# First query feature in PSUM and both value products in one buffer, in the attention core of a four-layer kernel

### What does this kernel compute?

```python
def _L1_attn_ref(x, w_qkvw, w_out):
    H = 16; G = 4; DIM = 128; HD = DIM // H // G        # HD = 2 features per head
    B, S, dim = x.shape
    qkvw = x @ w_qkvw
    ...                                                  # q, k, v, w cut out and regrouped
    q, k, v = (shp(q), shp(k), shp(v))                   # heads are the keys: 16 x 16 scores
    scores = q @ k.swapaxes(-2, -1) * HD ** (-0.5)
    attn = jax.nn.softmax(scores, axis=-1)
    o = (attn @ v).swapaxes(1, 2).reshape(B, S, dim)
    return o * w.reshape(B, S, dim) @ w_out
```

### What was edited?

The first query feature of each part is copied by ScalarE from SBUF into PSUM (asks, in a tile named near that also holds the first value feature vals, now without the unused second feature), and VectorE's first product reads it there. ScalarE makes these copies ahead of the exponential of the part before. v0 and v1 become one buffer v with an axis of two; TensorE sums both with matmuls of 256 columns, 16 of them for the 32 of 128 columns before, and begins on the first 8 keys while GpSimd works on the last 8. GpSimd's two instructions for the values become four. The last unit is taken out of the loop.

```diff
-V0_DVE = 4
+V0_DVE, V_CUT = 4, 8
...
-        v0, v1 = sb("v0", [P, PART]), sb("v1", [P, PART])
+        v = sb("v", [P, 2, PART])
...
-        vals = ps("vals", [P, NF * PAIR, AH])
+        near = ps("near", [P, 2, NF, AH])
+        vals, asks = near[:, 0, :, :], near[:, 1, :, :]
...
-        def value_product(ops, out, part, source, keys):
+        def value_product(ops, j, part, source, keys):
...
-            return ops.tensor_tensor(cube(out[:, :])[:, keys], cube(e[:, part, :])[:, keys], value, ALU.mult)
+            return ops.tensor_tensor(cube(v[:, j, :])[:, keys], cube(e[:, part, :])[:, keys], value, ALU.mult)
...
-            with engine.Fori(2, UNITS) as m:
+            with engine.Fori(2, UNITS - 1) as m:
                 for part in range(2):
                     unit(m, part, 2)
+            for part in range(2):
+                unit(UNITS - 1, part, 2)
...
-                    for kind, (src, ready) in enumerate(((e[:, part, :], s.e_ready), (v0[:, :], s.w0_ready), (v1[:, :], s.w1_ready))):
-                        pe.wait_ge(ready, n + 1)
-                        for g in range(AH):
-                            if kind == 1 and g == V0_DVE:
-                                pe.wait_ge(s.w0_rest, n + 1)
-                            last = nc.tensor.matmul(sum_ps[:, part, kind * ROW:(kind + 1) * ROW], k.ident[:, :],
-                                                    src[:, g * ROW:(g + 1) * ROW], start=g == 0, stop=g == AH - 1)
+                    pe.wait_ge(s.e_ready, n + 1)
+                    for g in range(AH):
+                        nc.tensor.matmul(sum_ps[:, part, 0:ROW], k.ident[:, :], e[:, part, g * ROW:(g + 1) * ROW],
+                                         start=g == 0, stop=g == AH - 1)
+                    pe.wait_ge(s.w0_ready, n + 1)
+                    for g in range(AH):
+                        if g in (0, V_CUT):
+                            pe.wait_ge(s.w_ready, 2 * n + 1 + g // V_CUT)
+                        last = nc.tensor.matmul(sum_ps[:, part, ROW:3 * ROW].rearrange("p (j r) -> p j r", r=ROW), k.ident[:, :],
+                                                v[:, :, g * ROW:(g + 1) * ROW], start=g == 0, stop=g == AH - 1)
                     last.then_inc(s.sum_psum, 1)
...
                 def keep_values(m):
-                    act.wait_ge(s.w0_ready, 2 * m)
                     at = 2 * NF * PAIR
-                    nc.scalar.activation(vals[:, :, :], qkvw[:, ds(m, 1), at:at + NF * PAIR, :].rearrange("p m f h -> p (m f) h"),
+                    nc.scalar.activation(vals[:, :, :], qkvw[:, ds(m, 1), at:at + NF * PAIR - 1:PAIR, :].rearrange("p m f h -> p (m f) h"),
                                          ACT.Copy).then_inc(s.vals_ready, 1)
+
+                def keep_asks(m, part):
+                    nc.scalar.activation(asks[:, part * PF:(part + 1) * PF, :], feature(m, part, 0, 0), ACT.Copy).then_inc(s.asks_ready, 1)

                 def unit(m, part, behind):
                     if part and behind == 2:
                         copy_back(m - 2)
-                    exponentials(m, part)
+                    if part or behind:
+                        act.wait_ge(s.w0_ready, 2 * m + part)
+                    else:
+                        act.wait_ge(s.p0_ready, 1)
                     if part == 0:
                         keep_values(m)
+                        keep_asks(m, 1)
+                    elif not isinstance(m, int) or m + 1 < UNITS:
+                        keep_asks(m + 1, 0)
+                    exponentials(m, part)
+                keep_asks(0, 0)
...
-                    nc.vector.tensor_tensor(cube(score[:, :]), as_query(feature(m, part, 0, 0)), as_key(feature(m, part, 1, 0)),
-                                            ALU.mult).then_inc(s.p0_ready, 1)
+                    dve.wait_ge(s.asks_ready, 2 * m + part + 1)
+                    nc.vector.tensor_tensor(cube(score[:, :]), as_query(asks[:, part * PF:(part + 1) * PF, :]),
+                                            as_key(feature(m, part, 1, 0)), ALU.mult).then_inc(s.p0_ready, 1)
...
-                    value_product(nc.gpsimd, v0, part, feature(m, part, 2, 0), slice(V0_DVE, AH)).then_inc(s.w0_rest, 1)
-                    value_product(nc.gpsimd, v1, part, feature(m, part, 2, 1), slice(0, AH)).then_inc(s.w1_ready, 1)
+                    for keys in (slice(0, V_CUT), slice(V_CUT, AH)):
+                        value_product(nc.gpsimd, 1, part, feature(m, part, 2, 1), keys)
+                        value_product(nc.gpsimd, 0, part, feature(m, part, 2, 0), slice(max(V0_DVE, keys.start), keys.stop))\
+                            .then_inc(s.w_ready, 1)
```

More of the change, by code:

```diff
@@ L2109, in attention_layer @@
         s.p0_ready, s.p1_ready, s.s_ready, s.top_ready, s.s2_ready = sems("p0_ready p1_ready s_ready top_ready s2_ready")
-        s.e_ready, s.w0_ready, s.w0_rest, s.w1_ready = sems("e_ready w0_ready w0_rest w1_ready")
+        s.e_ready, s.w0_ready, s.w_ready, s.asks_ready = sems("e_ready w0_ready w_ready asks_ready")
         s.sum_psum, s.r_ready = sems("sum_psum r_ready")
@@ L2238, in first_value @@
                     dve.wait_ge(s.vals_ready, m + 1)
-                    value_product(nc.vector, v0, part, vals[:, part * PF * PAIR:(part + 1) * PF * PAIR:PAIR, :], slice(0, V0_DVE)).then_inc(s.w0_ready, 1)
+                    value_product(nc.vector, 0, part, vals[:, part * PF:(part + 1) * PF, :], slice(0, V0_DVE)).then_inc(s.w0_ready, 1)
                 def finish(m, part):
```

### Where does the old version spend its time?

One profiled execution on the slowest core, in us unless ns is written; L12 is line 12 of the kernel. 1 busy time (PEld: TensorE's weight loads), 2 busy tenths in 40 slices (PEclk: granted clock), 3 DMA queues, 4 the chain that ended last, 5 costly groups with the idle time before them and its releaser, 6 DMA issues. The chain is left out here.

```text
span 1809.4 us, 22746 instructions
## 1 busy us (share of the span) xinstructions
PE 1203.0 (66%) x7110; PEld 979.0 (54%) x7110; DVE 1271.6 (70%) x2468; ACT 789.2 (44%) x1572; POOL 905.6 (50%) x724
## 2 busy tenths in 40 slices
PE   3619993078788888767199940366656889864665
PEld 2517882066666666656178830244434888863444
DVE  4727773578778778646267735699757999957994
ACT  3408884355554555533088844234243111113331
POOL 3744774334333333316637651266514988934563
PEclk9959996579887888765599975588768999987887
DMA  5774763000000000001547731000000010110001
GB/s 153 264 250 171 247 241 99 23 1 1 0 0 0 0 0 0 1 1 47 197 160 248 247 115 47 0 1 1 1 7 0 13 18 17 23 23 1 0 1 47
DMA packets 75309, 120.59 MB, mean 67 GB/s; under 512 B 28784, under 2 KB 52192, under 8 KB 68320
## 3 DMA queue, kind: packets, MB, share of 16 engines
q1 hardware_dynamic: 63168, 98.93, 17.0%
q0 software_dynamic: 9984, 20.73, 3.3%
q10 hardware_dynamic: 2080, 0.02, 0.1%
HBM read 79.79 MB, written 39.85 MB: 66 GB/s over the span
## 5 line engine op out<-in xcount | busy, mean ns | idle before, releaser
L815 POOL DMA_INDIRECT moe_z<-moe_arena x184 | 205.2, 1115 | 148.3 <-DVE moe_arena L790 105.6
L783 DVE TENSOR_TENSOR moe_rounded<-moe_arena,moe_rounded 128x512 fp32r<-128x512 f32 x184 | 129.7, 705 | 62.5 <-ACT moe_arena L751 56.3
L628 POOL DMA_INDIRECT moe_xg<-moe_arena,route_idx x128 | 124.0, 969 | 63.6 <-issue 36.9
L2134 POOL TENSOR_TENSOR attn_v<-attn_e,attn_qkvw 128x1536 f32<-128x1536 f32 (+1 forms) x32 | 136.9, 4298 | 31.7 <-ACT attn_e L2191 19.0
L1585 POOL TENSOR_TENSOR ssm_l_aul<-ssm_upto,ssm_l_al 128x1024 fp32r<-128x1024 f32 x32 | 89.3, 2808 | 95.8 <-DVE ssm_l_al L1463 95.8
L2157 PE MATMUL attn_sum<-attn_v,const_ident 128*128 128x128 f32 x1024 | 125.0, 285 | 16.2 <-DVE attn_v L2134 14.0
L2157 PEld LDWEIGHTS attn_sum<-attn_v,const_ident 128*128 128x128 f32 x1024 | 122.2, 201 | 18.2 <-DVE attn_v L2134 15.6
L751 ACT ACTIVATE moe_arena<-moe_banks,moe_w 128x512 f32<-128x512 f32 x184 | 125.2, 683 | 0.0
L1746 PE MATMUL fp_g_ps<-fp_wg,fp_xqt 128*128 128x352 f32 x128 | 72.1, 656 | 64.0 <-DVE fp_h L1871 52.3
L750 ACT ACTIVATE moe_rounded<-moe_banks,moe_w 128x512 fp32r<-128x512 f32 x138 | 95.2, 690 | 41.6 <-PE moe_banks L703 27.9
L2191 ACT ACTIVATE attn_e<-attn_score 128x2048 f32<-128x2048 f32 x16 | 30.0, 1877 | 184.7 <-DVE attn_score L2231 184.7
(11 more groups left out here) (331 smaller groups left out, 3972.3 us busy)
## 6 DMA issues: line engine op xcount, KB each, us to landing
moe_w<-moe_wpack SPq DMA_DIRECT2D x46, 1032.0 KB, 5.1
moe_arena<-moe_xg SPq DMA_DIRECT2D x46, 264.0 KB, 4.7
moe_wpack<-moe_rounded SPq DMA_DIRECT2D x8, 1024.0 KB, 4.8
moe_arena<-moe_z SPq DMA_DIRECT2D x16, 512.0 KB, 3.8
moe_xg<-moe_arena SPq DMA_DIRECT2D x24, 264.0 KB, 5.0
moe_arena<-in_L_ffn_w_dram SPq DMA_DIRECT2D x16, 256.0 KB, 5.8
moe_z<-moe_arena POOLq DMA_INDIRECT x184, 3.3
moe_xg<-moe_arena,route_idx POOLq DMA_INDIRECT x128
```

The lines of the kernel that those rows point to most:

```text
L628: nc.gpsimd.indirect_dma_start(m.xg[:, :], bass.IndirectOffsetOnAxis(ap=idx[:, j, i:i + 1], axis=0), rows[:, j, i, :], None).then_inc(m.sc ...
L783: nc.vector.tensor_tensor(hl[:, i, :], h[:, i, :], hh[:, i, :].bitcast(FP32), ALU.subtract).then_inc(m.hl_ready, 1)
L815: nc.gpsimd.indirect_dma_start(m.z[:, :], bass.IndirectOffsetOnAxis(ap=xb[:, b % XBUFS, i, D:D + 1].bitcast(INT32), axis=0), orow[:, b % O ...
L2134: return ops.tensor_tensor(cube(out[:, :])[:, keys], cube(e[:, part, :])[:, keys], value, ALU.mult)
```

### How long did it take before?

| what | before |
|---|---|
| time, median of 3 (lowest to highest) | 1817.4 us (1814.75 to 1818.25) |
| the profiled execution: time, span | 1811.14 us, 1809.4 us |
| mean granted clock of TensorE | 0.809 |
| attention core, from its first to its last product | 1374.9 to about 1614 us of the span |
| VectorE, TensorE, ScalarE, GpSimd busy in the whole span | 1271.6, 1203.0, 789.2, 905.6 us |

### What was predicted before the run?

VectorE sets the distance of the attention core's 16 parts, 14.07 us; 1.2 to 1.7 us saved over 15 periods gives 18 to 25 us, plus under 2 us of tail: about 22 us off 1817.4, so 1795.5 us, within 1786 to 1807.

### Did it help?

Faster: a run takes 1.6% less time than it did.

The changed kernel takes 1789.95 us (median, 1785.0 to 1792.19) against 1817.83 us (1814.75 to 1821.91): a ratio of 0.9842 with a 95% interval of 0.9813 to 0.987, that is 27.9 us less. These are medians of four executions each.

A forecast was written before the change was run, and what follows sets the result against it.

The forecast's parts named there:

- Main cause: Attention core: VectorE's first product, both operands in SBUF, and GpSimd's value products delay each other; query in PSUM gives 2.29 us.
- The size of VectorE's saving: Attention core: first product's mean falls from 3.98 to 2.29 us, 1.69 us a part, 27 us in 16 parts.
- TensorE as the next limit: Attention core: TensorE's about 11.3 us a part plus projection-back turnaround with ScalarE keeps parts at 12.4 to 12.9 us.
- Wide matmuls: TensorE's value sums (7.41 us) gain an estimated 5% from wider matmuls, no more, as the columns stay the same.
- Halves of the keys: End of the attention core: the halves shorten only the tail, by under 2 us.
- The risk named: Attention core: denser TensorE work lowers the clock from 0.92, value buffer waits, period 14.4 us, 1822 us; slower 0.04.

### Why was the prediction right, and where its steps missed?

The forecast was 1795.5 us (1786 to 1807), 22 us less than before; the kernel takes 1789.95 us, 27.9 us less. Its main mechanism held; two terms of its sum did not, and both made the forecast of the gain too small, so the number was not saved by errors that cancel. Only the shorter tail came for another reason than the one given. The work of the attention core comes in 16 equal parts, of which the 12 from the fourth first product to the last are called the steady stretch here.

**Main cause.** The prediction said that VectorE's first product is held up because both of its operands lie in SBUF beside GpSimd's work. Right. The first product, an instruction of VectorE with both operands in SBUF, had to wait for GpSimd instructions that read SBUF, which made its mean 3.98 us instead of 2.30; with its query in PSUM it runs at 2.30 us beside the same GpSimd work. With the query part of the change alone (the two value buffers and their sums as before) the kernel took 1787.3 us, which is the whole gain within the noise. With everything changed but the copy put in SBUF instead of PSUM it took 1812.1 us. So the place of this one operand is worth 22.2 us of the 27.9 in the changed kernel. The other 5.7 us are no second cause to be added: the value part alone (one buffer v, sums of 256 columns, halves of the keys) gave 6.4 us (1811.4 us), for the most part out of the same wait, and the query part alone got all of the gain without it. ScalarE's new order and the last unit taken out of the loop were not run alone; both stand in the kernels that gained only 5.7 and 6.4 us. Nor is PSUM simply faster to read: where GpSimd was not ahead of it, the first product took 2.30 us with both operands in SBUF too. The Trainium skill names the cause of such a wait on its page "SBUF — State Buffer", in the section on the two sides of SBUF: VectorE and GpSimd have one port pair in common, "an exclusive lock, not a bandwidth split", which a VectorE instruction with two SBUF inputs needs against a GpSimd instruction that reads SBUF, and the later one waits for the whole of the earlier. The trace agrees: the first product took 6.01 us behind a GpSimd instruction of 2048 elements, the very first one, up to 5.03 us behind one of 1536, 4.12 us behind one of 1024, and 2.30 us with one input in PSUM.

**The size of VectorE's saving.** The prediction took it from the first products alone: 3.98 - 2.29 = 1.69 us a part. In the steady stretch they gave 1.63 us, near enough, but the distance of parts fell by 2.10 us, from 14.20 to 12.09. What the prediction put at nothing is the gating (the product of the normalised result with w): its two products of 128x128 also read two operands in SBUF, and before the change they met GpSimd's product for the second feature whenever that ran late, in four of these 12 parts. In this part of the kernel before they took 2.06 us:

```profile
1510.86 3.90 POOL L2280 TENSOR_TENSOR attn_p<-attn_qkvw 128x2048 f32 x1
...
1513.24 2.06 DVE L2253 TENSOR_TENSOR attn_ow<-attn_on,attn_qkvw 128x128 f32<-128x128 f32 x2
```

GpSimd's second product ended at 1514.76 us and the gating, begun 1.52 us ahead of that, could only then go on. In the changed kernel GpSimd no longer loses about 2 us to the first product, its second product is over before the gating begins (1478.31 + 3.89 = 1482.20 against 1482.61 us), and the gating takes 0.68 us. That gave 0.45 us a part, 5.4 us in the 12. Ahead of the steady stretch there is one part in which the gating got longer, 3.27 us for 2.17.

**TensorE as the next limit.** Wrong. The prediction gave TensorE about 11.3 us of work a part, which is right (134.82 / 12 = 11.24), and then held back up to 0.5 us a part for it and its turnaround with ScalarE (12.4 to 12.9 us). The parts came 12.24 us apart over the stage, and from the first first product to the last VectorE never waited for the sums. GpSimd does: it bears TensorE's lateness, and has the time for it, since it is busy 128.4 of 145.2 us. The two misses go the same way. The middle of what was forecast is 12.65 us; without the time held back the prediction's own figures give 14.07 - 1.69 = 12.38; measured is 12.24. Over 15 periods the first step is 4 us and the second, the gating less what the first products fell short, 2 us: together about the 6 us between the 22 forecast and the 27.9 measured.

**Wide matmuls.** The prediction gave TensorE's value sums 5% from 256 columns for 128, an estimate for which it named no row. They gave 3 to 5% (7.07 us for the value sums after, 7.31 to 7.41 with matmuls of 128 columns, all at a granted clock of 1.00), and that is worth nothing here: with the sums of 128 columns the steady distance is 12.10 us, with those of 256 columns 12.09.

**Halves of the keys.** GpSimd's value products are cut at 8 of 16 keys, and the prediction gave this a tail shorter by under 2 us (the tail is the time from the last first product's start to the end of the core). The tail did shrink, from 40.7 to 38.0 us, but with the query part alone, without the halves, it is 38.1 us: the last first product took 5.03 us before and 2.30 after, as much as the tail lost. What the halves do is to make room for the wide matmuls: a matmul that sums both value products needs both, and with the wide matmuls but without the halves the kernel took 1833.4 us. The separate buffers, v0 summed while GpSimd makes v1, had that overlap already. By itself the value part gave 6.4 us, mostly because shorter GpSimd instructions make a shorter wait for the first product (mean 3.63 us for 3.98); once the query is in PSUM there is no such wait, and the 6.4 us are gone.

**The risk named.** The way to a slower kernel was that a denser TensorE lowers the granted clock, the value buffer waits for the sums, and the period becomes 14.4 us. In the steady stretch the clock rose from 0.95 to 1.00, with TensorE busy 93% of the time (134.82 of 145.20 us) instead of 87% (147.66 of 170.40 us). A period near that one, 14.52 us with a clock of 0.91 over the stage, came only in the kernel without the halves, where the single value buffer did wait for the sums in full.

### What carries over to other kernels?

Where VectorE and GpSimd work side by side, look at the spread of durations of one VectorE instruction with two SBUF operands: 2.3 us at its shortest and 5 to 6 at its longest for the same shape is time waited for, though the profile counts it as busy. One small copy of one operand to PSUM by an idle ScalarE (0.28 us for 128x128) takes that wait away from both engines, and whatever GpSimd then finishes earlier frees further VectorE instructions too. Before paying for a second part of a change, run each part alone: here one part is the whole gain, and the other's own gain was for the most part the same wait, counted twice.

### What did the runs show of the hardware beyond the forecast?

The wait is for the one GpSimd instruction that is under way, not for the group. In the kernel before, the next two rows show the first of GpSimd's two value products starting 0.49 us ahead of VectorE's first product,

```profile
1515.34 2.93 POOL L2134 TENSOR_TENSOR attn_v<-attn_e,attn_qkvw 128x1536 f32<-128x1536 f32 x1 [0.58 <-PE attn_sum L2157]
1515.83 4.61 DVE L2218 TENSOR_TENSOR attn_score<-attn_qkvw 128x2048 f32 x1
```

and 1515.34 + 2.93 - 1515.83 + 2.29 = 4.73 us, near the 4.61 measured, with the second value product behind it. The longest in the steady stretch, where GpSimd was 0.18 us ahead, gives 5.17 us by the same sum for 5.03 measured:

```profile
1443.26 3.06 POOL L2134 TENSOR_TENSOR attn_v<-attn_e,attn_qkvw 128x1536 f32<-128x1536 f32 x1 [0.27 <-PE attn_sum L2157]
1443.44 5.03 DVE L2218 TENSOR_TENSOR attn_score<-attn_qkvw 128x2048 f32 x1
```

With GpSimd's first instruction at 1024 elements, as in this row of the kernel with the value part only, and the first product starting 0.06 us behind such an instruction, the same sum gives 2.00 - 0.06 + 2.29 = 4.23 us for 4.12 measured.

```profile
1454.56 2.00 POOL L2135 TENSOR_TENSOR attn_v<-attn_e,attn_qkvw 128x1024 f32<-128x1024 f32 x1
```

Who comes first is not held up: where the first product of the kernel before started ahead of GpSimd it took 2.30 us, and GpSimd's two value products then took 8.48 us instead of 6.74. An even sharing between the two engines would have made the first product longer here too.

```profile
1430.25 2.30 DVE L2218 TENSOR_TENSOR attn_score<-attn_qkvw 128x2048 f32 x1
1430.64 8.48 POOL L2134 TENSOR_TENSOR attn_v<-attn_e,attn_qkvw 128x1536 f32<-128x1536 f32 x2 [2.43 <-PE attn_sum L2157]
```
